# Holding the scatter to the second layer's expert slots until the last attention batch is weighed

### What does this kernel compute?

```python
xn = _layernorm(x)
x = x + _L0_attn_ref(xn, Wqkv, Wout) + _L0_ffn_ref(xn, wg, W, b)      # causal attention; 8 experts, top 1, capacity 512
xn = _layernorm(x)
x = x + _L1_attn_ref(xn, ...) + _L1_ffn_ref(xn, ...)
# _L1_attn_ref: scores at 38 offsets behind each query plus a position bias, softmax, a sigmoid gate, output product
# _L1_ffn_ref:
logits = xf @ gate_w + gate_b
top_w, top_i = jax.lax.top_k(logits, 2)
gw = softmax(top_w)
combine = (gw[:, :, None] * one_hot(top_i, 8)).sum(axis=1)
for e in range(8):
    h = gelu(xf @ w1[e] + b1[e])
    out = out + combine[:, e:e + 1] * (h @ w2[e] + b2[e])
shared = gelu(xf @ ws1 + bs1) @ ws2 + bs2
```

### What does the change do?

The early call for 8 tiles goes. All 64 scatters are issued together behind the attention loop, and a wait for all 32 batches' `heads_done` (16 per layer, VectorE's last step of weighing) stands ahead of them.

```diff
-EARLY, EARLY1 = 12, 8
+EARLY = 12
 ...
                 if not last:
                     power(s + 1)
                     gather0(s - NS + 2)
-                if last:
-                    scatter1(0, EARLY1)
                 if not first:
                     pad(s, 1, 8 * s)
                     gates(s, 1, 2 * s)
 ...
             steps(pool, body1, NS)
-            scatter1(EARLY1, NT)
+            pool.wait_ge(heads_done, 2 * B)
+            scatter1(0, NT)
```

### What did one profiled run look like?

One profiled execution on the slowest core, in us unless ns is written; L12 is line 12 of the kernel. 1 busy time (PEld: TensorE's weight loads), 2 busy tenths in 40 slices (PEclk: granted clock), 3 DMA queues, 4 the chain that ended last, 5 costly groups with the idle time before them and its releaser, 6 DMA issues.

```text
span 1300.2 us, 25545 instructions
## 1 busy us (share of the span) xinstructions
PE 943.5 (73%) x9002; PEld 647.8 (50%) x9002; DVE 667.1 (51%) x2325; ACT 368.1 (28%) x691; POOL 330.5 (25%) x341
## 2 busy tenths in 40 slices
PE   4876778767544888898989888652288999984056
PEld 2444445444342566665656566431156888862034
DVE  5866766674434667777767777730161222210034
ACT  2443434332111323333223323110033333330021
POOL 5311222126722203112121202257500000037700
PEclk9977888787775899999979999875599999996578
DMA  7633333322243112121212123011113666632112
GB/s 222 175 87 94 109 109 109 103 78 75 65 120 95 57 43 75 30 69 32 65 32 65 41 80 64 22 55 53 37 47 90 190 193 192 192 110 60 52 38 65
DMA packets 127358, 113.41 MB, mean 87 GB/s; under 512 B 10781, under 2 KB 110824, under 8 KB 124232
## 3 DMA queue, kind: packets, MB, share of 16 engines
q1 hardware_dynamic: 121032, 99.84, 27.1%
q0 software_dynamic: 6272, 12.86, 3.6%
HBM read 70.63 MB, written 37.83 MB: 83 GB/s over the span
## 4 chain that ended last, share of the span: by engine, by line
PE 29%; issue 29%; DVE 16%; another core or an unknown queue 11%; DMA 6%; SPq 4%; POOL 3%; ACT 1%; DVEq 0%; POOLq 0%; ACTq 0%
PE psN L1388 4%; PE psN L1728 3%; DMA tables<-in_L_ffn_w 3%; PE psS L1554 3%; DVE psS L894 2%; PE psS L1695 2%; PE psN L1704 2%; PE psS L1551 2%; PE psS L1718 1%; PE psS L1540 1%; DVE wide_all L881 1%; DVE psS L892 1%; DVE xn L668 1%; POOL rstd L486 1%
## 5 line engine op out<-in xcount | busy, mean ns | idle before, releaser
L1388 PE MATMUL psN<-wide_all,vpad 128*32 128x256 f32 (+1 forms) x2048 | 134.8, 367 | 31.3 <-issue 30.4
L1388 PE MATMUL psN<-wide_all,ones_pad 128*32 128x256 f32 (+1 forms) x2048 | 133.8, 370 | 9.3 <-issue 9.0
L1176 ACT ACTIVATE wide_all<-psS 128x768 f32<-128x768 f32 x128 | 96.8, 809 | 134.3 <-PE psS L1369 116.6
L881 DVE TENSOR_TENSOR wide_all<-psS,tables 128x384 f32<-128x384 f32 x128 | 68.8, 553 | 120.0 <-PE psS L1540 60.6
L1262 ACT ACTIVATE wide_all<-psS 128x384 f32<-128x384 f32 x128 | 61.1, 490 | 242.5 <-PE psS L1540 173.7
L631 POOL DMA_INDIRECT tables<-y_slots,slots_at x64 | 61.1, 955 | 244.2 <-DMA y_slots<-tables 225.0
L1551 PE MATMUL psS<-qs,ks 96*128 96x128 bf16 (+1 forms) x512 | 108.4, 258 | 18.8 <-DVE smax L894 13.4
L687 DVE SCALAR_TENSOR_TENSOR wide_all<-wide_all,diagcap 128x1024 f32<-128x1024 f32 x64 | 78.5, 1227 | 77.6 <-ACT wide_all L1176 75.1
L894 DVE CUSTOM_DVE_ANT_0 psS<-psS,tables 128x256 f32<-128x256 f32 x256 | 118.3, 462 | 0.0
L892 DVE CUSTOM_DVE_ANT_0 psS<-psS,tables 128x128 f32<-128x128 f32 x256 | 82.0, 320 | 69.9 <-issue 69.7
L1554 PE MATMUL psS<-tables,flip 128*128 128x128 bf16 (+1 forms) x768 | 107.0, 257 | 3.8 <-issue 3.8
(11 more groups left out here) (272 smaller groups left out, 1740.8 us busy)
## 6 DMA issues: line engine op xcount, KB each, us to landing
tables<-in_L_ffn_w SPq DMA_DIRECT2D x80, 256.0 KB, 3.1
scr_q<-q_parts SPq DMA_DIRECT2D x32, 192.0 KB, 2.3
scr_k<-k_parts SPq DMA_DIRECT2D x32, 192.0 KB, 2.3
qs<-scr_q SPq DMA_DIRECT2D x32, 192.0 KB
ks<-scr_k SPq DMA_DIRECT2D x32, 192.0 KB
x_slots<-ones_sq SPq DMA_DIRECT2D x8, 640.0 KB, 6.7
tables<-x_slots SPq DMA_DIRECT2D x40, 128.0 KB, 2.3
y_slots<-tables SPq DMA_DIRECT2D x40, 128.0 KB, 3.0
```

Of the source, the lines that this page charges most:

```text
L881: dve.tensor_tensor(probs[q][:, 2 * half + 1, :], psS[half][:, 1, 0:QW], btab[:, 8 * half + 4 + q, :], ALU.add).then_inc(biased, 1)
L1176: act.activation(probs[q][:, 2 * half:2 * half + 2, :], psS[half][:, :, 0:QW], ACT.Exp, scale=SCALE).then_inc(exp_done, 1)
L1388: last = pe.matmul(psN[u][VW * g:VW * (g + 1), at + to[0]:at + to[1]], w, probs[q][:, g, cols[0]:cols[1]], start=(q == 0 and part == 0 and ...
```

### What were the times without the change?

| what | value |
|---|---|
| timed runs, median | 1176.01 us |
| span of the profiled execution | 1300.2 us |
| TensorE busy | 943.5 us (73%) |
| VectorE busy | 667.1 us (51%) |
| ScalarE busy | 368.1 us (28%) |
| GpSimd busy | 330.5 us (25%) |
| software DMA queue | 6272 packets, 12.86 MB, 3.6% of 16 engines |
| mean granted TensorE clock | 0.851 of full |

### What did the forecast say?

Attention bounds the block stage's start in the profile; without stalls, scatters and shared product meet near 921. Afterwards scatters end at 971 to 986, 50 to 65 us later, less a few us for the pad: about +50, 1226 us, range 1168 to 1244.

### Did it help?

Change in run time: +4.9%.

The kernel after took 1230.95 us (median of 4 runs, 1222.72 to 1239.75), the kernel before 1176.83 us beside it: ratio 1.0488, 95% interval 1.0414 to 1.0563. It is slower by 54 us.

A forecast was written before the change was run, and what follows sets the result against it.

The forecast's parts named there:

- the scatter of 64 DMAs is on GpSimd's pace: Ahead of block 0 of the routed experts: 64 scatters, 0.97 us each plus 0.30 us to the next, take 81 us.
- the profiled stalls of 53 and 73 us are absent from timed runs: VectorE and ScalarE idle 53.3 us beside the scatters and 72.6 us beside the final gathers; timed runs mostly free of them.
- The stalls to take off, 68 us: Attention before the change: without stalls, heads end at 972.8 - 68.2 = 905, or nearer 890 if small gaps close too.
- both meet near 921: Before the change, without stalls: scatters end near 837.9 + 81 + 2 = 921, and step 0's shared product also near 921.
- The 14 us for the shared product: Step 0's shared product, before the change: needs about 14 us after the heads end.
- The few us given back by the pad of the last batch: The last batch's pad, no longer behind 16 scatters, gives back a few us of the 50 to 65 us delay.
- The size, +50 us: Whole kernel: about 50 us slower, 1226 us; chance of slower by over 2% 0.66.
- the forecast's own 50 to 65 us: Scatters begin at 890 to 905 and end at 971 to 986 after the change, 50 to 65 us later than before.
- The strongest way to no loss: Stalls also in timed runs: attention ends some 68 us sooner, scatters run alone, about 1176 us; chance of within 2% 0.22.

### Why was the prediction right in sign and size, and where it was off?

The main cause: the first block of routed experts may not be loaded before all 64 scatters are in, and GpSimd issues them one by one, 1.275 us apart (873.1 to 953.4 us for 63 intervals), so they need 82 us. Before, they ran from the moment the slots were known, most of them beside the last attention step, and the last one started 83 us after the slots; held until the last heads, which come 59 us after the slots, the last one starts at 139 us. The first block load moved from 86 to 143 us behind the slots, 57 us, and the kernel from 1176.83 to 1230.95 us, 54 us. In that hole of the new kernel, 890 to 950 us, no engine but GpSimd executed anything.

- **The step that the scatter of 64 DMAs is on GpSimd's pace and needs 81 us** held: 80.3 us from first to last start, 968 ns each with 0.30 us between them. Leaving half of the scatters out brought the first load 39 us closer to the slots and took the kernel from 1230.95 to 1196.08 us.
- **The step that the profiled stalls of 53 and 73 us are absent from timed runs**, which decided the sign, held. (In the first profile of the unchanged kernel VectorE and ScalarE stood still that long, once beside the scatters and once beside the final gathers, with no recorded releaser.) The forecast drew it from the span being 124 us over the timed median. A second profile of the unchanged kernel took 1174.3 us and had no such stall; TensorE was busy 17 of every 20 us beside the scatters. The 22 other timed runs of before and its copy beside the experiments lie between 1168.59 and 1182.93 us, so none had it. The reason named for them, engines starved of code or held by their trace, is shown by no run: the stalls appeared in one execution only, and their cause stays open. That trace speaks against a late transfer of code: its view of DMA traffic from 877 to 941 us lists the software queue alone and nothing on the two instruction queues, yet the stall ended at 938.5 us; the same holds from 1214 to 1247 us, where the second one ended at 1246.7 us. Both ended soon after GpSimd's run of indirect DMAs did, whose last ones started at 930.9 and 1236.2 us.
- **The stalls to take off, 68 us, so that the heads would end at 905 us, or nearer 890, in the first profile's time**: the slots are written there at 837.1 us, and 60 us later, as the second profile has it, is 897 us, between the two.
- **The step that failed was "both meet near 921"**, that the scatters and the shared product of step 0 end together before the change. The scatters' end was right: their last start is 83 us behind the slots in the second profile, which is 920 us in the first one's time, and with the landing 922. The 14 us for the shared product were right too (14.8 us, heads to its last add). What was off is where it began: the sum used 905, the later of its two ends for the heads, where 897 leads to 912 us. In the second profile the shared product ends at 898.2 us and the first load is issued at 909.1, so the old kernel was already waiting for GpSimd by 11 us. That took nothing from the forecast, since the later of the two sets the start; it is why putting off the scatters costs from the first microsecond.
- **The few us given back by the pad of the last batch**, no longer behind 16 scatters: nothing that can be told apart. The pad came 21 us behind the slots before and 12 us after, but the heads ended 60 and 59 us behind them; in neither trace does TensorE list a wait for those values.
- **The size, +50 us**, was low by 4 us. The first load moved by 57 us, inside the forecast's own 50 to 65 us; it took 50, the low end, partly for that pad. Its sum also added 2 us for the landing of the last scatter before the change and not after it. The timed runs do not tell 50 from 57 us, as the interval of the loss is 49 to 66 us (ratio 1.0414 to 1.0563); that the mechanism is worth 57 is read from the traces.
- **The strongest way to no loss**, that the stalls are real everywhere and attention gets 68 us back, fell with the second profile: attention takes 60 us behind the slots with scatters beside it and 59 us without.
- **A rival of the measured loss**, that TensorE's idle stretch costs by itself, through its clock for one: it fell to 1.2 GHz (granted 0.50) in the hole, but from the first load to the end the new kernel took 264.2 us against 263.3 us, so this is worth about 1 us at most.

Split by experiments: taking only the wait out of the new kernel gave 1193.29 us, so the wait is worth 38 us; without it the missing early call still costs 18 us, against the 1175.26 us of the kernel before that was timed beside it. The two add up to 56 us against the 54 measured. Putting only the early call for 16 scatters back and keeping the wait gave 1212.26 us, 19 us less than the new kernel, for 16 scatters that are worth 20.4 us at GpSimd's pace.

### What carries over to other kernels?

A long run of indirect DMAs is a serial job of its engine: count them, multiply by the interval in the trace, and start the job the moment its indices are known, because, once its consumer waits for the last one, each microsecond of delay is one of the kernel (here 57 us of delay cost 54). To check whether such a job is on the path, compare its last start plus landing with the consumer's first load, not with the engines' busy shares: GpSimd was busy 27% of the new kernel's span, and yet set the start of the blocks.

Compare the profiled span with the timed runs before reading stalls; where they differ by as much as the stalls sum to, take another profile before building on them.

### What did the runs show of the hardware that was not expected?

- In one execution of the kernel before, VectorE and ScalarE stood for more than 50 us with no recorded releaser beside GpSimd's scatters, and again for 72.6 us beside its gathers, 124 us in all over the timed median; in five other profiles, of this kernel and of variants with the same gathers and the same scatters (one with half of them), no engine lists such a wait.
- 46 scatters beside a busy attention step cost it nothing that shows: 60 us from the slots to the heads with them (second profile of the kernel before), 59 us without. The scatters kept their pace too, a median of 970 ns each in that profile and 968 ns where they ran almost alone.
